# Attention of a four-layer network, ordered in cycles of two steps

### What is the reference?

```python
def attention(x, Wq, Wk, Wv, Wo):               # shapes differ a little by layer
    q, k, v = project(layernorm(x))             # 16 heads of 64
    scores = einsum('bqhk,bshk->bhqs', q, k) * scale      # causal or masked in two layers
    attn = softmax(scores, axis=-1)
    return x + einsum('bhqs,bshk->bqhk', attn, v) @ Wo
# between: mixture of 8 experts, channel mix, two ordinary feed-forward parts
```

### Which lines change?

Every engine's order of work is regrouped into cycles of two steps. TensorE does a row block (both steps' scores, the bases of the last cycle's units, the excess of up to two new units) and then a column block (value products of the cycle before, and jobs in three slots, in banks 7, 2 and 3). A second unit of a cycle writes its excess to banks 0 and 1 and is clipped into a buffer of its own, which takes the place of the expert weights; these are loaded after the first attention. The denominators share a tile with their inverses. The loops over pairs are written out. The core of the diff; the `stage` functions that these cycles replace are in the listing above:

```diff
-MAXB, OUT, MISC = 4, 6, 7
+SCA, SCB, MAXB, OUT, MISC = 0, 2, 4, 6, 7
+SLOT_BANK = (MISC, SCB, SCB + 1)
...
             self.qk = [("Q", 0), ("K", 0), ("Q", 1), ("K", 1), ("K", 2), ("Q", 2), ("Q", 3), ("K", 3)]
-            qk_at, v_at = (0, 1, 5, 6, 11, 12, 16, 18), (5, 6, 11, 12)
-            mt_at, den_at, v_slot, wait = (-5, -3, 3, 10), (4, 8, 14, 21), 1, 3
+            qk_at = ((0, 1), (1, 2), (2, 1), (3, 2), (4, 0), (5, 2), (7, 0), (8, 2))
+            v_at = ((4, 1), (6, 2), (7, 1), (9, 0))
+            mt_at = ((-4, 0), (-2, 0), (1, 1), (5, 0))
+            den_at = ((2, 0), (5, 1), (8, 1), (10, 0))
+            op_at = ((4, 2), (7, 2), (10, 2), (12, 2))
         else:
             self.qk = [("K", 0), ("K", 1), ("K", 2), ("K", 3), ("Q", 0), ("Q", 1), ("Q", 2), ("Q", 3)]
-            qk_at, v_at = (0, 1, 3, 4, 5, 8, 9, 11), (12, 13, 16, 17)
-            mt_at, den_at, v_slot, wait = (-2, 6, 14, 22), (10, 18, 26, 34), 0, 4
-        op_at = [k + wait + 1 for k in den_at]
-        self.jobs = [(k - self.K, 0, kind, c) for k, (kind, c) in zip(qk_at, self.qk)]
-        self.jobs += [(k - self.K, v_slot, "V", c) for c, k in enumerate(v_at)]
-        self.jobs += [(k, 0, "mt", c) for c, k in enumerate(mt_at)]
-        self.jobs += [(k, 0, "den", c) for c, k in enumerate(den_at)]
-        self.jobs += [(k, 0, "op", c) for c, k in enumerate(op_at)]
+            qk_at = ((0, 1), (1, 0), (2, 1), (3, 1), (4, 1), (5, 0), (6, 1), (7, 1))
+            v_at = ((8, 1), (9, 0), (11, 1), (12, 1))
+            mt_at = ((-1, 0), (3, 0), (7, 0), (11, 0))
+            den_at = ((4, 0), (8, 0), (12, 0), (16, 0))
+            op_at = ((6, 0), (10, 0), (14, 0), (18, 0))
+        self.jobs = [(g - self.G, sl, kind, c) for (g, sl), (kind, c) in zip(qk_at, self.qk)]
+        self.jobs += [(g - self.G, sl, "V", c) for c, (g, sl) in enumerate(v_at)]
+        self.jobs += [(g, sl, "mt", c) for c, (g, sl) in enumerate(mt_at)]
+        self.jobs += [(g, sl, "den", c) for c, (g, sl) in enumerate(den_at)]
+        self.jobs += [(g, sl, "op", c) for c, (g, sl) in enumerate(op_at)]
...
+        self.mul_at = [(g + 2, c) for c, (g, _) in enumerate(den_at)]
+        self.inv_at = [(g + 1, c) for c, (g, _) in enumerate(den_at)]
+        self.out_at = [(k // 2, c) for c, k in enumerate(self.end)]
+        self.X = self.G * PAIRS + 3
...
-        den = sb("den", [P, CH])
+        den = rden
...
+        over2 = wexp[:].rearrange("p (m e) f -> p m (e f)", m=2)
...
-            return over if b == MAXB else work[:, 2 * RING - 2:2 * RING, :]
+        def excess_of(slot):
+
+            return over2 if slot else over
...
+                def row_block(x):
+
+                    n, g = x // L.G, x % L.G
+                    p = n % 2
+                    tiles = 4 * x
+                    pending = {sl: (m, u) for sl, m, u in L.units_in(x - 1)}
+                    c = L.steps[2 * g][0]
+                    if 0 in pending:
+                        m, u = pending[0]
+                        base(m, m % 2, u)
+                    if g == 0:
+                        pe.wait_ge(s["lo_ready"], 8 * n + 8)
+                        if L.featured:
+                            pe.wait_ge(s["bias_in"], 64 * n + 64)
+                    if 2 * g == L.first[c]:
+                        pe.wait_ge(s["mrow_done"], 64 * (NC * n + c + 1))
+                    at_least(pe, s["p_ready"], tiles - 1)
+                    if 1 in pending:
+                        m, u = pending[1]
+                        pe.wait_ge(s["relu_ready"], L.NR * m + L.relus_to[u] + 1)
+                    scores(n, p, 2 * g, 0)
+                    at_least(pe, s["p_ready"], tiles)
+                    for b in SLOT_BANK[1:]:
+                        if job_at[b] is not None:
+                            released(*job_at[b])
+                            job_at[b] = None
+                    scores(n, p, 2 * g, 1)
+                    m0 = L.tile0_in(x)
+                    if m0 is not None:
+                        pe.wait_ge(s["bias_in"], 64 * m0 + 64)
+                        tile0(m0, m0 % 2)
+                        pe.wait_ge(s["p_ready"], tiles + 1)
+                        scores(n, p, 2 * g + 1, 0)
+                    if 1 in pending:
+                        m, u = pending[1]
+                        at_least(pe, s["top_ready"], L.NTOP * m + L.tops_to[u])
+                        base(m, m % 2, u)
+                    if m0 is None:
+                        pe.wait_ge(s["p_ready"], tiles + 1)
+                        scores(n, p, 2 * g + 1, 0)
+                    pe.wait_ge(s["p_ready"], tiles + 2)
+                    scores(n, p, 2 * g + 1, 1)
+                    units = L.units_in(x)
+                    for sl, m, u in units:
+                        if sl:
+                            pe.wait_ge(s["p_ready"], tiles + 3)
+                        at_least(pe, s["top_ready"], L.NTOP * units[0][1] + L.tops_to[units[0][2]])
+                        excess(m, m % 2, u, SCA if sl else MAXB)
+
+                def column_block(x):
+
+                    def jobs(slot):
+                        for sl, kind, m, c in L.jobs_in(x):
                             if sl == slot:
+                                b = SLOT_BANK[sl]
+                                if sl and L.main(x):
+                                    pe.wait_ge(s["p_ready"], 4 * x + 4)
+                                if job_at[b] is not None:
+                                    released(*job_at[b])
+                                job(kind, m, c, m % 2, b)
+                                job_at[b] = (kind, m, c)
+
+                    jobs(0)
+                    for half in range(2):
+                        if 0 < x <= L.G * PAIRS:
+                            n, g = (x - 1) // L.G, (x - 1) % L.G
+                            values(n, n % 2, 2 * g + half)
+                        jobs(1 + half)
...
+                opening()
+                job_at = [None] * 8
+                for at in range(L.X):
+                    if L.main(at):
+                        row_block(at)
+                    column_block(at)
...
+                def cycle(x):
+                    n, g = x // L.G, x % L.G
+
+                    def jobs(slot):
+                        for sl, kind, m, c in L.jobs_in(x):
+                            if sl == slot:
+                                job(kind, m, c, m % 2, SLOT_BANK[sl])
+
+                    if L.main(x):
+                        for j in range(4):
+                            tile = 4 * x + j
+                            q0 = L.steps[2 * g + j // 2][1][j % 2][1]
+                            e = tile % RING
+                            act.wait_ge(s["st_ready"], tile + 1)
+                            if tile >= RING:
+                                m, k = (tile - RING) // (2 * K), (tile - RING) % (2 * K) // 2
+                                act.wait_ge(s["acc_ready"], L.NS * m + L.sums_to[k + 1])
+                                act.wait_ge(s["pv_done"], (tile - RING) // 2 + 1)
+                            b = SCB if j % 2 else SCA
+                            act.activation(work[:, 2 * e:2 * e + 2, q0:CH], ps[:, b:b + 2, q0:CH], ACT.Exp,
+                                           scale=L.scale).then_inc(s["p_ready"], 1)
+                    for slot in range(2):
+                        for sl, m, u in L.units_in(x):
+                            if sl == slot:
                                 w = L.units[u][-1][2] + L.units[u][-1][4] * P
-                                act.wait_ge(s["md_ready"], L.NR * h + L.relus_to[u] + 1)
-                                act.activation(over[:, :, 0:w], ps[:, MAXB:MAXB + 2, 0:w], ACT.Relu).then_inc(s["relu_ready"], 1)
-                        for sl, rel, kind, c in jobs:
-                            if sl == 1:
-                                job(kind, n + rel, c, par[rel])
-                        for _, rel, _, c in L.here(L.copies, k, main, prep, tail):
-                            copy_out(n + rel, c)
+                                b = SCA if sl else MAXB
+                                act.wait_ge(s["md_ready"], L.NR * m + L.relus_to[u] + 1)
+                                act.activation(excess_of(sl)[:, :, 0:w], ps[:, b:b + 2, 0:w], ACT.Relu)\
+                                    .then_inc(s["relu_ready"], 1)
+                        jobs(slot)
+                    for m, c in L.due(L.out_at, x):
+                        copy_out(m, c)
+                    jobs(2)
...
+                def cycle(x):
+                    before_ = L.units_in(x - 1)
+                    sums = sums_of(x) if L.main(x) else []
+                    last = sums_of(x - 1)[-1:] if 0 < x and L.main(x - 1) else []
+
+                    def jobs(slot):
+                        for sl, kind, m, c in L.jobs_in(x):
+                            if sl == slot:
+                                job(kind, m, c, m % 2, SLOT_BANK[sl])
+
+                    for sl, m, u in before_:
```

(223 more changed lines are left out.)

31 lines of the change are left out of this document (17 added, 14 removed).

### Where does the old version spend its time?

How to read it: one execution, slowest core, us unless ns; L and a number is a source line. 1 busy time by engine, 2 the same in 40 slices (tenths; PEclk the granted TensorE clock), 3 DMA queues, 4 the chain that set the end, 5 groups by cost and what they waited for, 6 DMA issues and landing times.

```text
span 4056.9 us, 69226 instructions
## 1 busy us (share of the span) xinstructions
PE 3683.7 (91%) x25781; PEld 1829.9 (45%) x25781; DVE 2962.3 (73%) x5821; ACT 2270.1 (56%) x2635; POOL 11.1 (0%) x17
## 2 busy tenths in 40 slices
PE   4999999999999869888888896789999999999997
PEld 2444444444444335444444444334444444444444
DVE  6787787777878676666666666377787877878784
ACT  3666666666666415555455452466666656666663
POOL 1000000000000000000000000000000000000000
PEclk9999999999999989999999997899999999999998
DMA  1000000000000000000000000000000000000000
GB/s 54 7 9 9 9 11 7 10 9 9 9 7 9 14 1 9 15 12 15 9 15 10 13 12 6 13 9 11 8 11 7 11 10 7 11 7 9 7 9 16
DMA packets 44430, 44.66 MB, mean 11 GB/s; under 512 B 16466, under 2 KB 30554, under 8 KB 43834
## 3 DMA queue, kind: packets, MB, share of 16 engines
q1 hardware_dynamic: 44090, 40.09, 3.3%
HBM read 37.56 MB, written 1.70 MB: 10 GB/s over the span
## 4 chain that ended last, share of the span: by engine, by line
PE 70%; DVE 16%; issue 6%; ACT 6%; DMA 1%; SPq 1%; ACTq 0%; DVEq 0%
PE ps L565 66%; DVE acc L1190 4%; DVE over L1210 4%; ACT work L996 3%; DVE x L1341 1%; ACT over L1006 1%; PE ps L876 1%; PE ps L865 1%; DVE Kl L1133 1%; DVE stats L1106 1%; DVE oN L1168 1%; PE ps L554 1%; DVE mrow L1151 1%; PE ps L905 0%; DVE acc L1180 0%
## 5 line engine op out<-in xcount | busy, mean ns | idle before, releaser
L996 ACT ACTIVATE work<-ps 128x1024 f32<-128x1024 f32 (+1 forms) x1344 | 1265.6, 992 | 1205.2 <-PE ps L565 1205.2
L1190 DVE TENSOR_TENSOR acc<-acc,work 128x1024 f32<-128x1024 f32 (+2 forms) x1152 | 1361.2, 1182 | 327.4 <-ACT work L996 264.6
L565 PE MATMUL ps<-work,V 128*64 128x512 f32 (+3 forms) x5376 | 1263.0, 583 | 0.0
L565 PE MATMUL ps<-Qh,Kh 64*128 64x512 f32 (+3 forms) x2688 | 647.5, 477 | 8.8 <-issue 4.8
L1006 ACT ACTIVATE over<-ps 128x1024 f32<-128x1024 f32 x639 | 639.9, 1001 | 26.3 <-PE ps L565 25.8
L565 PEld LDWEIGHTS ps<-work,V 128*64 128x64 f32 x5376 | 398.4, 137 | 517.3 <-issue 453.2
L1210 DVE CUSTOM_DVE_ANT_0 over<-ps,over,mpart 128x512 f32<-128x512 f32 (+3 forms) x732 | 478.4, 690 | 188.6 <-PE ps L565 184.6
L565 PE MATMUL ps<-Qh,Kl 64*128 64x512 f32 (+3 forms) x2688 | 525.0, 386 | 0.0
L565 PE MATMUL ps<-Ql,Kh 64*128 64x512 f32 (+3 forms) x2688 | 519.9, 382 | 0.0
L565 PE MATMUL ps<-auxQ,auxK 64*128 64x512 bf16 (+3 forms) x2688 | 518.1, 380 | 0.0
L1210 DVE CUSTOM_DVE_ANT_0 over<-ps,over 128x512 f32<-128x512 f32 (+3 forms) x736 | 413.4, 600 | 132.1 <-PE ps L565 130.0
(11 more groups left out here) (186 smaller groups left out, 2239.0 us busy)
## 6 DMA issues: line engine op xcount, KB each, us to landing
rden<-inverse_sums SPq DMA_DIRECT2D x192, 128.0 KB, 2.9
auxQ<-mrow SPq DMA_DIRECT2D x384, 1.0 KB
wqk<-in_wqk SPq DMA_DIRECT2D x24, 128.0 KB, 2.3
dcomp<-den SPq DMA_DIRECT2D x192, 2.0 KB
wv<-in_wv SPq DMA_DIRECT2D x24, 64.0 KB, 2.2
inverse_sums<-rcomp SPq DMA_DIRECT2D x96, 4.0 KB, 1.3
work<-in_mlp_w SPq DMA_DIRECT2D x1, 1024.0 KB
work<-in_c_aux SPq DMA_DIRECT2D x1, 1024.0 KB, 4.7
```

The source lines that it names most:

```text
L565: return pe.matmul(o, w, m, start=start, stop=stop, skip_group_check=True)
L996: act.activation(work[:, 2 * e:2 * e + 2, q0:CH], ps[:, 2 * two:2 * two + 2, q0:CH], ACT.Exp, scale=L.scale).then_inc(s["p_ready"], 1)
L1190: dve.tensor_tensor(o, o, work[:, slots[two]:slots[two] + 2, q0:CH], ALU.add).then_inc(s["acc_ready"], 1)
```

### How long did it take before?

| What | Value |
| --- | --- |
| median of three runs | 4065.98 us |
| profiled execution, its own time | 4058.89 us |
| span of the profile | 4056.9 us |
| busy: TensorE, VectorE, ScalarE | 3683.7 us (91%), 2962.3 us (73%), 2270.1 us (56%) |
| TensorE busy, 600 to 800 us (first attention) | 191.83 of 200 us |
| TensorE busy, 1700 to 1900 us (causal attention) | 177.76 of 200 us |
| TensorE busy, 2800 to 3000 us (last attention) | 195.90 of 200 us |
| granted TensorE clock in these three stretches | 1.00, 0.99, 1.00 of full speed |

### Faster or slower?

Run time went down by 3.4%.

The changed kernel takes 3925.88 us (median of four runs, 3922.28 to 3927.96) against 4065.07 us before: a ratio of 0.9658, with a 95% interval of 0.9642 to 0.9675. The forecast was 3935 us, 3840 to 4045. The profiled execution took 3927.83 us for a span of 3925.9 us.

What follows compares the result with a forecast made beforehand. TensorE, busy nearly throughout, was taken to bound all three attentions through its work and pauses. The sum was 4066 - 124 - 45 + 40 = 3937 us; the forecast was 3935 us, range 3840 to 4045 us.

Steps and rivals of the forecast that it cites:

- A pass of shapes: TensorE, all attentions: going from rows to columns and back costs 0.37 us; 336 passes go, saving 124 us.
- The wait of the third and fourth score tile: Row block: these tiles wait for bank pairs, partly covered by the second unit's base; adds 0.1 us per cycle, 35 us.
- The pause ahead of the maxima: TensorE's 78.7 us pause, 59.2 us of it for VectorE's earlier maxima; 45 us taken back.
- The 5 us set aside for normalising and row maxima: Normalising and the row maxima are ready later in the changed order; perhaps 5 us added.
- The forecast's way to slower: VectorE late with first unit's maxima; second base, last scores, next cycle slide: 0.9 us per cycle, about 4200 us; slower 0.16.

### Why was the prediction right, and where its sum was not?

The total was right: 3935 us forecast, 3925.88 us measured. That it came so close was luck. The gain is 139 us and has three parts; the forecast saw one of them, gave it more than twice what it brought, and so made up for the two that it left out.

**Main cause, by part.** Writing out the loops alone brought 33 us (4033.73 us against 4066.38 before; 24 to 41 us by its 95% interval). Giving each job of the causal attention a step of its own as well brought another 49 us (3984.85 us), with the order of steps and the banks as before. What then remains to the changed kernel, 3984.85 - 3925.88 = 59 us, is the regrouping into cycles: fewer changes of matmul shape, fewer pauses for the maxima, the last waits between causal jobs, less the new waits for exponentials. By the intervals each of the three is uncertain by about 10 us. In the traces this last part is mainly idle time: of 53 us of span, 43 us are idle time of TensorE and 11 us its busy time.

**A pass of shapes, from scores and maxima to value products and back, was forecast at 0.37 us, 124 us for the 336 that go.** Supported in size, though not by a clean run. Putting one pass per cycle back cost 159 us, of which 87 us were a new wait for the row maxima, and it also removed about 0.44 us per cycle of waiting for exponentials while 0.16 us of waiting came up at the excess; a second one cost 68 us, with 0.22 us of waiting removed. With these waits accounted for a pass costs 0.4 to 0.5 us, as an estimate; the net price of 0.20 us was not the same in all attentions. The Trainium skill, TensorEngine Tiling (Array Packing), Key Properties, says that a change of tiling mode drains TensorE. The trace agrees: from the maxima to the value products it takes 0.43 to 0.50 us before and about 0.43 us in the median after the change, where 0.23 us is usual inside the shape.

**The wait of the third and fourth score tile was forecast at 0.1 us per cycle, 35 us.** Of the terms that the forecast had, this one failed most. From the base of a cycle's second unit to the excess of the next units, with two score tiles between them, the changed kernel takes 2.36 us in the median of the first attention; with value products moved in between, so that the exponentials are ready, it takes 2.02 us, of which 0.11 us are that move's own change of shape. The wait is thus about 0.44 us per cycle. Over 336 cycles that would be 148 us, as an upper estimate, since causal tiles are partly narrower and some cycles have no second base. The forecast set 0.99 us of ScalarE against 0.93 us of TensorE and took the difference; it left out the time from the last score to the start of the exponential and from its end to the next score. That wait takes back most of what the passes gave: between the kernel before with loops written out and causal jobs spread and the changed one, TensorE's busy time fell by only 3664.3 - 3653.8 = 11 us, though 336 passes are gone.

**The pause ahead of the maxima was forecast to give 45 us back.** It fell from 78.7 to 31.6 us, as forecast; 7 us of that came with the loops written out, which left 71.8 us. Not all of it was kept: the pause ahead of the scores, 2.0 us with the loops written out, is 26.1 us in the changed kernel. The 5 us set aside for normalising and row maxima that are ready later went the other way for the one and as expected for the other: waits for normalised outputs (`oN`) fell from 28.0 to 19.9 us, and those for the rows of maxima (`mrow`) rose from 1.9 to 6.0 us.

**The loops were not in the forecast at all**, although the trace before had the number: head pairs of the first attention inside the loop took 167.6 us in the mean, those outside 164.9. TensorE's idle time at the one jump back of each loop makes up 6.8 us of the 33. Neither was **the distance between jobs.** The causal attention had 34 jobs directly behind another, which by the trace with the loops written out waited about 1.55 us each for the bank to be read out, 53 us in all; the new schedule has none. It is the spacing and not the two added banks: the changed kernel with all causal jobs in one bank took 3927.14 us, but with the causal jobs of a cycle also side by side 4043.30 us.

**The forecast's way to slower, VectorE late with the first unit's maxima so that the second base and all behind it slide, did not come.** Both units' bases go through one pair of banks, but VectorE was mostly in time: all waits of TensorE for maxima (`mcol` and `mpart`) fell from 90.7 to 56.0 us.

So the forecast missed 82 us of gain (33 + 49) and overrated the cycles by nearly as much: its 4066 - 3935 = 131 us for them stand against 59 us measured. The two errors, 82 and 72 us, all but cancel.

### What carries over to other kernels?

Two jobs that share a bank need work between them that does not: count the places where one stands directly behind another before adding banks. When an order is regrouped to save switches of an engine, work out what then follows what through the same buffer, hand-over times included; here the buffer's wait took back most of the switches' gain. A right total does not show that the terms were right: compare the parts stage by stage.

### What did the runs show of the hardware that was not expected?

A wait can hide inside the busy time of TensorE. The changed kernel's trace puts only 4.5 us of TensorE's idle time down to exponentials, while start-to-start distances show about 0.44 us per cycle: a matmul pair's row lasts 0.39 us where the next pair usually starts after 0.23 us, and that covers gaps this short. The weight loads show more of it, since 114.4 us of their idle time in the changed kernel, in 453 places, ended with an exponential, against 41.1 us in 115 places before. The loops of two iterations in each attention cost 33 us of the kernel's time. At the one jump back of each, TensorE stood idle for 1.94 to 2.81 us; the cause of the rest stays open.
